# Post-norm attention and mixture of experts: the last stage's sums leave PSUM through ACT, and the powers of batches four and five are taken one by one

### Which function is being tuned?

```python
n = jnp.arange(x.shape[0])
out0 = all_out[n, top2_i[:, 0]]
out1 = all_out[n, top2_i[:, 1]]
moe_out = w[:, 0:1] * out0 + w[:, 1:2] * out1
result = jnp.clip(x + moe_out, -100.0, 100.0).reshape(Bb, Ss, Dd)
...
x = _layernorm(x + _L0_ffn_ref(x, ...), axis=-1)

def _layernorm(x, axis=-1, eps=1e-05):
    m = jnp.mean(x, axis=axis, keepdims=True)
    v = jnp.var(x, axis=axis, keepdims=True)
    return (x - m) / jnp.sqrt(v + eps)
```

### What does the change do?

ACT copies each batch's sums from its PSUM bank into the batch's `fin` buffer, and DVE then clips that buffer in place in SBUF. A new semaphore, `sum_taken`, stands between the two. ACT's work of the last stage now has a fixed order that mixes eight copies ("take") with the eight batches of scaling ("scale"). A copy into a `fin` buffer that is used for the second time waits until the statistics of the batch that used it first are taken. The group (4, 5) of `SPREADS` becomes two groups of one batch. Nothing else is touched: PE, the loads, the additions, the statistics and the stores are as they were.

```diff
@@ -225,7 +225,7 @@
             top_link hot_ready rank_link pos_ready slot_ready
             gate_exp first_link tab_link free_known tables_ready padded gate_link 
             xsT_filled xsT_copied w_copied h_filled gelu_done y_filled y_copied
-            diag_ready summed clipped residual_pool residual_dve fin_stats fin_aggr fin_terms fin_rstd fin_off
+            diag_ready summed sum_taken clipped residual_pool residual_dve fin_stats fin_aggr fin_terms fin_rstd fin_off
             fin_ready
             """.split()}
         ITEMS = ("m", "ot", "q", "k", "va", "vb", "on", "woa", "wob", "rk")
@@ -362,8 +362,11 @@
         DVE_AHEAD = 4
 
 
-        SPREADS = ((0, 1), (2, 3), (4, 5), (6,), (7,))
+        SPREADS = ((0, 1), (2, 3), (4,), (5,), (6,), (7,))
         POOL_ADDS = {0: 0, 2: 0, 4: 1}
+
+        LAST_ACT = ("take", 0), ("take", 1), ("take", 2), ("take", 3), ("take", 4), ("scale", 0), ("scale", 1), \
+            ("take", 5), ("take", 6), ("scale", 2), ("take", 7), *(("scale", q) for q in range(3, B))
         TAIL_STEPS = {"pe": 12, "act": 12, "dve": 13}
         TABLE_STEP = 13
         TAKE_STEP = 16
@@ -908,7 +911,14 @@
                 if DIAG_FROM <= j < DIAG_FROM + B * TOPK * NQ:
                     diagonal(j - DIAG_FROM)
 
-            for q in range(B):
+            def take_sum(q):
+                act.wait_ge(S["summed"], q + 1)
+                if q >= FIN:
+
+                    act.wait_ge(S["fin_stats"], NQ * (q - FIN + 1))
+                act.activation(fin[:, q % FIN, :], psum[:, q, :], ACT.Copy).then_inc(S["sum_taken"], 1)
+
+            def scale_rows(q):
                 act.wait_ge(S["fin_off"], 1 + [q in these for these in SPREADS].index(True))
                 for n in range(NQ):
                     rows = xr[:, q * T + P * n:q * T + P * n + P]
@@ -916,6 +926,12 @@
                                           scale=fin_rs[:, q % 4, n:n + 1])
                     if n % 2:
                         last.then_inc(S["fin_ready"], 1)
+
+            for what, q in LAST_ACT:
+                if what == "take":
+                    take_sum(q)
+                else:
+                    scale_rows(q)
 
 
         @block.tensor
@@ -1631,8 +1647,9 @@
             for q in range(B + 1):
                 if q < B:
                     rows = xr[:, q * T:(q + 1) * T]
-                    dve.wait_ge(S["summed"], q + 1)
-                    dve.tensor_scalar(fin[:, q % FIN, :], psum[:, q, :], 100.0, -100.0, ALU.min, ALU.max).then_inc(S["clipped"], 1)
+                    dve.wait_ge(S["sum_taken"], q + 1)
+                    dve.tensor_scalar(fin[:, q % FIN, :], fin[:, q % FIN, :], 100.0, -100.0, ALU.min, ALU.max
+                                      ).then_inc(S["clipped"], 1)
                 g = q - 1
                 if g >= 0:
                     if g in POOL_ADDS:
```

### Where does the old version spend its time?

The page is one execution under the profiler, slowest core; times in us unless marked ns, Lnnn a source line. Parts: engine busy times, 40 slices in busy tenths (PEclk is TensorE's granted clock), DMA queues, the critical chain, the costliest instruction groups (busy, mean ns, idle before and its releaser), DMA issues.

```text
span 501.9 us, 11159 instructions
## 1 busy us (share of the span) xinstructions
PE 426.0 (85%) x3556; PEld 267.4 (53%) x3589; DVE 393.5 (78%) x975; ACT 330.3 (66%) x809; POOL 282.0 (56%) x455
## 2 busy tenths in 40 slices
PE   5789999999999999999999989978779898884770
PEld 2354455445446445445445544525768787774770
DVE  6987879988988998898898899877887666650291
ACT  4285676876866776777686675675678797870054
POOL 6022334245834835645664574678777777777173
PEclk9999999999999999999999999999889999997996
DMA  5657397434344445254344332014154333331563
GB/s 165 197 159 203 106 293 224 146 120 147 117 146 118 117 144 162 84 176 148 91 149 133 117 93 65 28 50 125 53 146 126 98 102 96 82 84 31 182 211 110
DMA packets 74392, 64.58 MB, mean 129 GB/s; under 512 B 9030, under 2 KB 68685, under 8 KB 74336
## 3 DMA queue, kind: packets, MB, share of 16 engines
q1 hardware_dynamic: 68528, 55.08, 37.2%
q0 software_dynamic: 4512, 8.54, 5.2%
q10 hardware_dynamic: 1296, 0.27, 0.3%
HBM read 36.88 MB, written 25.46 MB: 124 GB/s over the span
## 4 chain that ended last, share of the span: by engine, by line
PE 35%; DVE 32%; DMA 11%; issue 8%; POOL 5%; ACT 5%; ACTq 1%; DVEq 0%; SPq 0%; another core or an unknown queue 0%; POOLq 0%
DVE nmax L1313 17%; PE psum L986 9%; PE psum L945 6%; PE psum L968 6%; DMA o_dram<-probs,xs 4%; POOL o_dram L730 3%; DMA experts<-o_dram 3%; DMA xs<-xs_dram 3%; PE psum L1007 3%; PE psum L953 3%; DVE ov L1321 3%; PE psum L1014 2%; DVE w_cur L1531 2%; PE psum L1173 2%; PE psum L1154 2%
## 5 line engine op out<-in xcount | busy, mean ns | idle before, releaser
L779 ACT ACTIVATE probs<-psum 128x512 f32<-128x512 f32 x320 | 180.1, 596 | 81.2 <-PE psum L968 47.6
L1313 DVE TENSOR_REDUCE nmax<-psum 128x2 f32<-128x1024 f32 (+3 forms) x224 | 196.3, 912 | 23.8 <-PE psum L953 23.4
L663 POOL TENSOR_SCALAR_AFFINE_SELECT probs<-probs 128x256 f32<-128x256 f32 (+1 forms) x192 | 87.8, 485 | 125.4 <-ACT probs L779 124.7
L945 PE MATMUL psum<-kst,qst 128*128 128x512 bf16 (+2 forms) x511 | 109.5, 299 | 6.4 <-DVE nmax L1313 5.6
L968 PE MATMUL psum<-qst,kst 128*128 128x128 bf16 (+3 forms) x480 | 101.0, 295 | 7.1 <-ACT probs L779 2.7
L730 POOL DMA_INDIRECT o_dram<-probs,xs x77 | 77.8, 1010 | 24.4 <-issue 18.6
L986 PE MATMUL psum<-probs,vst 128*32 128x512 f32 (+3 forms) x1024 | 82.2, 439 | 1.6 <-POOL probs L663 1.4
L953 PE MATMUL psum<-bmask,bident 128*128 128x256 bf16 (+1 forms) x320 | 80.3, 251 | 0.1
L968 PEld LDWEIGHTS psum<-qst,kst 128*128 128x128 bf16 x512 | 40.1, 98 | 53.7 <-ACT probs L779 33.1
L945 PEld LDWEIGHTS psum<-kst,qst 128*128 128x128 bf16 x512 | 47.2, 98 | 33.0 <-DVE nmax L1313 12.3
L889 ACT ACTIVATE hT_sb<-psum,w_cur 128x128 f32<-128x128 f32 x154 | 48.3, 365 | 7.0 <-PE psum L1154 6.3
(11 more groups left out here) (200 smaller groups left out, 555.4 us busy)
## 6 DMA issues: line engine op xcount, KB each, us to landing
kst<-dk SPq DMA_DIRECT2D x62, 128.0 KB, 2.8
qst<-dq SPq DMA_DIRECT2D x31, 256.0 KB, 3.0
xs<-xs_dram SPq DMA_DIRECT2D x77, 66.0 KB, 2.0
experts<-o_dram SPq DMA_DIRECT2D x7, 512.0 KB, 4.6
dk<-k SPq DMA_DIRECT2D x7, 384.0 KB, 2.6
dq<-q SPq DMA_DIRECT2D x7, 384.0 KB
xT_sb<-in_xT SPq DMA_DIRECT2D x8, 256.0 KB, 3.2
xTv_sb<-in_xT SPq DMA_DIRECT2D x8, 256.0 KB, 3.2
```

The source lines that it names most:

```text
L663: pool.affine_select(out=view, in_=view, compare_op=ALU.is_ge, fill=0.0, base=0, pattern=[[0, view.shape[1]], [1, P]], channel_multiplier= ...
L779: act.activation(probs[:, c % 2, p, kk * T:(kk + 1) * T], ps_t[:, k % 2, :], ACT.Exp, scale=SCALE).then_inc(S["exp_done"], 1)
L945: pe.matmul(bank[:, at:at + w], qst[:, c, e, P * i:P * i + P], kst[:, c, h, e, 0:w], start=(at == 0), stop=False, skip_group_check=True)
L1313: last = dve.tensor_reduce(o, i, AX.X, ALU.max, negate=True)
```

### What were the times without the change?

| what | value |
|---|---|
| time, median of 3 runs (lowest to highest) | 504.38 us (504.09 to 507.2) |
| the profiled execution's own time | 503.82 us |
| its span | 501.9 us |
| PE, DVE, ACT, POOL busy | 85%, 78%, 66%, 56% of the span |
| mean granted clock of TensorE | 0.977 |

### Faster or slower?

About level: a run takes 0.48% more time than it did.

The changed kernel took 507.5 us (median of 32 runs, 505.86 to 509.51) where the kernel before took 504.8 (32 runs, 503.1 to 507.2). The ratio is 1.0048, 95% interval 1.0037 to 1.0059: about 2.4 us slower (the two medians differ by 2.7 us). The 504.38 us given for the kernel before were the median of its first three runs.

The account below looks back on a forecast made before the run. The prediction took ACT's scaling as the bound of the last 30 us: from 481.9, 12.5 us of scaling plus 2.0 of copies end at about 496.5, before 496.9. Forecast 504.1 us, range 503.2 to 505.3.

Parts of the forecast that it names:

- The step that failed first: ACT's queue, last stage: batch five's copy, behind scaling of batches zero and one, ends at 485.7, 2.6 us after its clip began before.
- a term that the sum had put at nothing: ACT before 481.9: five of eight copies, about 0.6 us each, fall where ACT had nothing to do.
- The second step: End of POOL's single powers: DVE's statistics end near 493, POOL's powers (1.04 us, estimated 2 with small operations) near 495.
- The third step: End of the last stage: ACT's queue from 481.9 holds 12.5 us scaling, 2.0 us copies, ends about 496.5; POOL just ahead.
- The slower case that the prediction named: Clip in SBUF stays 0.69 us; DVE ends at 493.8, POOL at 496, ACT's last batch at 497.6, giving 505.1 us.
- The sizes of the copy, the clip and the single power: Last stage: ACT copy about 0.6 us, DVE clip in SBUF about 0.42 us, POOL single power 1.04 us.
- 2.6 us of ACT's idle time: ACT, 481.66 to 490.64: 8.98 us, of which four batches took 6.4; splitting the power could take back some 2.6.

### Why was the prediction wrong?

The prediction was 504.1 us, practically no change, in a range from 503.2 to 505.3. (Its sum gives 504.0: ACT's end 0.4 us earlier than in a kernel of 504.38.) Measured were 507.5 us against 504.8 before, a ratio of 1.0048 (1.0037 to 1.0059).

**Main cause.** ACT now has two kinds of work in one queue, and DVE needs one of them at once. Batch five's sums were complete in PSUM at 484.65 us, but ACT had just begun to scale batches zero and one and copied them only from 487.75 on; DVE stood idle for 3.16 us until its clip at 488.36. Batch four's statistics, which DVE takes behind that clip, came late with it, and POOL stood idle for 1.43 us before it could start on the single powers of batches four to seven. These four run one after the other on POOL, and ACT's last scaling waits for the last of them. In all six traces with single powers, ACT's end came 1.68 or 1.69 us after the end of POOL's row. So the loss can be read from when the row begins and how long it is. Times are us from the issue of the first load of results in each trace:

| kernel | POOL's row begins | its length | ACT's end | ratio in total |
|---|---|---|---|---|
| single powers, no copies (two runs of one source) | 19.27 and 19.54 | 8.02 and 8.00 | 28.97 and 29.23 | 1.0024 and 0.9982 |
| only the five copies ahead of the scalings | 19.98 | 8.04 | 29.70 | 1.0023 |
| only the three copies among the scalings | 20.54 | 8.92 | 31.14 | 1.0055 |
| all eight, batch five's copy ahead of all scalings | 19.96 | 8.91 | 30.56 | 1.0045 |
| all eight (the changed kernel) | 21.46 | 8.92 | 32.06 | 1.0048 |

Against no copies at all the changed kernel loses some 3.0 us: 2.1 because the row begins late, and 0.9 because it is longer. The three late copies by themselves, 1.8 us of work, cost 2.0 us (1.1 and 0.9); the five early ones 0.6. Moving batch five's copy ahead of all scalings took back 1.5 us, all of it at the row's beginning. The kernel before, with a joint power of batches four and five, took 30.34 us to ACT's end, and 29.72 with four idle instructions added to POOL's end; the changed kernel's 32.06 and a wait at the program's end that is 0.5 us longer make up the measured 2.4 us. The last stages of kernels that do the same there thus differ by 0.3 to 0.6 us: the 2.0 and 3.0 us are clear of that, the 0.6 of the early copies are not. In total, the kernel with the late copies alone took 1.0037 to 1.0072 times as long as the one before, the one with the early copies alone 1.0 to 1.0046.

**The step that failed first: when the copy of batch five ends.** The prediction saw that this copy stands behind the scaling of batches zero and one, and put its end at 485.7, 19.1 us after the first load's issue. It came at 488.34, which is 19.85 us after it. The 0.7 us were lost before: ACT's first scaling began 16.2 us after that issue, and 15.3 had been forecast (481.9). Half a microsecond of this is not the copies': the matmuls of batch two, which wait for their load, began 8.75 us after the first load's issue in this trace and 8.25 in that of the kernel before. The rest is a term that the sum had put at nothing. It counted the five early copies as free because ACT was idle; ACT's idle time was indeed there, but each of the first batches now passes through ACT and DVE one after the other, and POOL's first power waits for them. In the five traces with the early copies the first offset was ready after 15.3 to 16.4 us, in the five without them after 14.8 to 15.4.

**The second step: when POOL is done.** The prediction had DVE's last statistics near 493 and put POOL's end one power of 2.0 us behind them, near 495 (28.4 us after the first load's issue). DVE's last statistics came at 495.57, 0.6 us later than that by the same measure. But POOL ended at 498.87 (30.4 us), 1.9 later, since it did not follow DVE's last statistics: these had been ready for 1.4 us when POOL came to batch seven. What counts is the row of four powers, from batch four's statistics on. By the prediction's own times it would have begun near 487.3 (1.6 us behind the end of batch five's copy, as in the trace) and ended at 495.3. It began 0.7 us later than that, and took 8.92 us and not 8.0.

**Why the row was longer.** It took 8.91 or 8.92 us in the three traces in which the clips of batches five to seven work in SBUF behind a copy, and 8.00 to 8.04 in the three in which they read PSUM; this does not depend on the order of ACT's queue. In the changed kernel all of it is in POOL's first group: two small operations took 0.86 and 0.48 us where others of their kind took 0.24 and 0.20. Both started beside DVE's addition in SBUF and ended with the DVE clip that followed it, at 490.81 against 490.78 and at 492.80 against 492.75. Before, with the clip reading PSUM, such an operation (0.59 us, from 487.68) ended at 488.27, after the addition (488.16) and in the middle of the clip (488.08 to 488.76), as DVE's rows in that trace say:

```profile
487.50 0.66 DVE L1654 TENSOR_TENSOR xr<-xr,qst 128x512 f32<-128x512 f32 x1
...
488.08 0.68 DVE L1635 TENSOR_SCALAR qst<-psum 128x512 f32<-128x512 f32 x1
```

So the shorter clip in SBUF most likely brought the cost for POOL; no run had the clip in SBUF without ACT's copy, so the two are not told apart. The Trainium skill, page "SBUF — State Buffer", section "SBUF: two separate sides", calls the port pair that DVE and GpSimd share "an **exclusive lock**, not a bandwidth split", taken by DVE operations in a 2-port mode or, against a GpSimd operation that reads SBUF, with two SBUF inputs; the two slow rows agree with it.

**The third step: what the end waits for.** The prediction had ACT as the limit, with 12.5 us of scaling and 2.0 us of copies in one piece, ending at 496.5 (29.9 us after the first load's issue). POOL's end, near 495, was called just ahead of ACT. But ACT's last batch takes 1.6 us, so by these numbers POOL was done just when that batch was to begin: there was no slack, and every delay of POOL goes straight to the end. POOL was 1.9 us late. ACT waited 0.48, 0.38, 0.37 and 0.37 us before its last four batches, and ended 32.06 us after the first load's issue, 2.1 later than forecast. Another 0.5 us came from the program's end, where the last wait was 3.5 us and not 2.9, which was not in the sum. The slower case that the prediction named, 505.1 us, had the right path, ACT's last batch behind POOL, but not for the reason given there: it had blamed a clip of 0.69 us, and the clip took 0.43.

**What was right.** The sizes of the copy, the clip and the single power. Splitting the power of batches four and five does help the stage: without copies ACT ends 0.5 to 1.4 us earlier than in the two kernels with the joint power (30.34 and 29.72 us); with all copies in, joint powers took 33.22 us where single ones took 32.06. The prediction had credited the split with 2.6 us of ACT's idle time, but 1.24 of these lay ahead of batch two and were a wait for the joint power of batches two and three, which is not changed; only the copies could fill them. With the copies and the joint power the kernel took 508.2 us, 1.0065 times that of before (1.004 to 1.009), so the split is not the cause of the loss. Half a microsecond of what it saves goes in the longer wait at the program's end, and in total its two runs without copies lie on either side of the kernel before (1.0024 and 0.9982).

**What stays open.** The totals of such kernels also float ahead of the stage. The same source with single powers alone was 1.0024 times the kernel before in one series and 0.9982 in another, and its stage began 469.77 and 468.38 us into the span, against 466.56 before and 468.84 with the four idle instructions at POOL's end. The trace of the kernel before is an early one: its own time was 503.82 us, a microsecond under the median. With batch five's copy moved ahead of all scalings, the trace to the end of the span was 1.5 us shorter than the changed kernel's (36.10 against 37.61 us). Its median was 1.3 us above that of before, where the changed kernel's was 2.7 above; yet its ratio, 1.0045 (1.0025 to 1.0065), hardly differs from the changed kernel's. Differences under 0.3% between these kernels rest on single traces of their last stage. Why the wait at the program's end is longer with single powers was not found.

### What carries over to other kernels?

An idle engine is not free room for work that another engine waits for: in its one queue, the new work waits for whatever stands in front of it, or holds up what stands behind. Before moving a step to such an engine, list its queue in order, mark when each item's input is ready, and follow the first late item through all that depends on it. Count an extra hop as latency of each batch, too, even where the added work fits into idle time. And where a row of small operations on another engine sets the end, add it up from its first input, not backwards from its last one.

### What did the runs show of the hardware?

A DVE clip of 128x512 f32 took 0.69 us out of PSUM and 0.43 us in SBUF. The Trainium skill, page "VectorE: DVE Perf Modes", section "What auto-detection actually checks", says that the engine takes a doubled mode if a single source and the destination are both in SBUF and their outer dimensions are even or equal; these two numbers agree with it.

The granted clock of TensorE was not the same in all executions between 340 and 350 us, where matmuls of the attention and of the experts alternate on PE. Sums of the windows (us, busy time and instructions of PE, PEld, DVE, ACT, POOL, then granted clock, DMA share, GB/s), the kernel before and then the one with single powers alone, first time:

```profile
340.00:350.00 10.00, 7.91 (x88) 5.25 (x81) 7.30 (x17) 5.25 (x16) 8.43 (x11) 1.00 0.58 143
```

```profile
340.00:350.00 10.00, 7.93 (x73) 4.20 (x73) 6.21 (x13) 4.58 (x11) 8.44 (x12) 0.83 0.53 129
```

A mean of 0.83 is some 3.4 us at 1.2 in place of 2.4 GHz (an estimate from that mean), and PE got 73 matmuls done where it did 88. Ahead of the drop PE had stood idle for 1.32 us; in the kernel before it stood idle for 1.43 us at the same place without one. Six of ten traces had this drop, and their last stages began at 468.4 to 469.8 us; four had not, the kernel before and the changed one among them, and theirs began at 466.3 to 468.5. So the drop goes with a late last stage, though no run shows how much of it is its work; it does not explain the 1.9 us by which it began later in the changed kernel's trace.
